# Experts' product and two of Strassen's products moved; VectorE takes GpSimd's elementwise work

### Which function is being tuned?

```python
out = conv(x, weight, padding=4, groups=4) + (c @ c_weight.T)[:, :, None] + bias[None, :, None]
base = xf @ base_W.T                    # [8192,1024] x [1024,1024]
logits = xf @ gate_W.T                  # 28 experts
top_vals, top_idx = top_k(logits, 2)
gate_full[rows, top_idx] += softmax(top_vals)
h = einsum('nd,erd->ner', xf, lora_A) * (gate_full * 2.0)[:, :, None]
lora_out = einsum('ner,eor->no', h, lora_B)
x = x + base + lora_out
```

### What does the change do?

The fifth contraction step is gone from Strassen's products: a product of one quad has 12 matmuls (336 in all), and the experts' product is made apart, six matmuls of 112 rows and 512 columns for each of the 16 quarters of the output (96), from hidden values and experts' matrices that have been split for it. The products P1 (A11 B11) and P2 (A12 B21) are made inside the first phase, straight from the split tiles that the side product uses, without split copies of their own. GpSimd keeps only the constants at the start; the low parts of x, the sums S and T1 and the first low parts of B are VectorE's. The side product is copied out of PSUM by ScalarE, and the gates are computed for four tiles at once, in two batches. The convolution uses three PSUM banks where it used four, 3 of 16 biases are added by VectorE where it was 7, 14 warm-up matmuls run where there were 7, the weights come as four 1 MB quarters, and the rows of the input have buffers for three quarters instead of two.

```diff
         @block.gpsimd
         def _(pool):
-            def split_x(chunk):
-                pool.wait_ge(x_hi_ready, chunk + 1)
-                pool.tensor_tensor(x_lo[:, chunk % X_SLOTS, :], x_raw_part(chunk),
-                                   x_hi[:, chunk % X_SLOTS, :].bitcast(F32), ALU.subtract).then_inc(x_lo_by_pool, 1)
...
-            def sum_s(phase, quad):
-                def operand(p):
-                    return a_flat(p, quad)
-                if phase == P_S1T1:
-                    pool.wait_ge(y_lo_ready, CHUNKS)
-                    pool.wait_ge(g_ready, 2 * quad + 2)
...
-                pool.wait_ge(b_hi_ready, step + 1)
-                pool.tensor_tensor(b_lo[0][:, step, :], b_raw(0, step), b_hi[0][:, step, :].bitcast(F32),
-                                   ALU.subtract).then_inc(first_b_lo_ready, 1)
...
             pool.wait_ge(ident_zeroed, 1)
             pool.affine_select(out=ident[:, :], in_=ident[:, :], compare_op=ALU.not_equal, fill=1.0,
                                base=0, pattern=[[-1, P]], channel_multiplier=1).then_inc(consts_ready, 1)
-            for chunk in range(CHUNKS):
-                if chunk not in X_LO_ON_VECTOR:
-                    split_x(chunk)
-            for step in range(HSTEPS):
-                split_first_b(step)
-            for step in range(HSTEPS):
-                sum_t1(step)
-            for quad in range(QUADS):
-                sum_s(P_S1T1, quad)
-            for k in range(PRODUCTS):
...
+            def base(bank, slot, matrix, first_quad, start, stop):
+                for step in range(HSTEPS):
+                    for i, (a, b) in enumerate(((a_hi, b_hi), (a_hi, b_lo), (a_lo, b_hi))):
+                        if first_quad and b is b_lo:
+                            pe.wait_ge(b_lo_ready, matrix * HSTEPS + step + 1)
+                        elif first_quad and a is a_hi:
+                            pe.wait_ge(b_hi_ready, matrix * HSTEPS + step + 1)
+                        last = nc.tensor.matmul(bank, a[:, slot, step, :], b[:, matrix % 2, step, :],
+                                                start=(start and step == 0 and i == 0),
+                                                stop=(stop and step == HSTEPS - 1 and i == 2), skip_group_check=True)
+                return last
...
+            def lora(bank, tile, cols, start):
+                for i, (k, a, b) in enumerate((k, a, b) for k in range(2)
+                                              for a, b in ((g_hi, lw_hi), (g_hi, lw_lo), (g_lo, lw_hi))):
+                    last = nc.tensor.matmul(bank, a[0:HALF, k, tile * P:(tile + 1) * P],
+                                            b[0:HALF, k, cols], start=(start and i == 0), stop=(i == 5),
+                                            skip_group_check=True)
+                return last
+            def wait_lora_weights(cols):
+                pe.wait_ge(lw_lo_ready, 2 * cols + 2)
+            def product1(quad):
+                pe.wait_ge(y_lo_ready, GROUPS * quad + PAIR)
+                if quad >= 2:
+                    wait_biased(pe, max(c for c in range(CHUNKS) if CONV_BANK[c] == quad - 2))
+                base(ps_x[:, quad, :], 2 * (2 * quad % Y_TILES), M_B11, quad == 0, True, True).then_inc(p1_done, 1)
+            def product2(quad):
+                if quad >= 1:
+                    pe.wait_ge(p2_added, quad)
+                base(ps_y[:, 2, :], 2 * (2 * quad % Y_TILES) + 1, M_B21, quad == 0, True, True).then_inc(p2_done, 1)
+            def unit(k, bank, matrix, start, stop):
+                pe.wait_ge(a_lo_ready, k + 1)
+                last = base(bank, unit_slot(k), matrix, k % QUADS == 0, start, stop)
+                last.then_inc(unit_done, 1)
+            def product6(quad):
+                pe.wait_ge(p1_added, quad + 1)
+                unit(A_S2 * QUADS + quad, ps_x[:, quad, :], M_T2, False, True)
+            def product7(quad):
...
+            def product4(quad):
+                pe.wait_ge(l22_added, quad + 1)
+                unit(A_22 * QUADS + quad, ps_x[:, quad, :], M_T4, True, False)
+                lora(ps_x[:, quad, :], 2 * quad + 1, slice(0, BANK), False).then_inc(l21_done, 1)
...
+            def lora11(quad):
+                if quad == 0:
+                    pe.wait_ge(g_lo_ready, 2 * GATE_BATCHES)
+                    wait_lora_weights(0)
+                lora(ps_y[:, quad, :], 2 * quad, slice(0, BANK), True).then_inc(l11_done, 1)
...
+            def lora22(quad):
+                if quad == 0:
+                    wait_lora_weights(1)
+                pe.wait_ge(u3_added, quad + 1)
+                lora(ps_x[:, quad, :], 2 * quad + 1, slice(BANK, 2 * BANK), False).then_inc(l22_done, 1)
...
+            convolve(0)
+            make_bias()
+            for chunk in range(1, 6):
                 convolve(chunk)
...
-            pe.wait_ge(bias_ready, 1)
             pe.wait_ge(consts_ready, 2)
-            for tile in range(FIRST_FREE_SIDE):
-                side(tile)
-                for chunk in range(SIDE_LAG + PAIR * tile, SIDE_LAG + PAIR * (tile + 1)):
+            for quad in range(QUADS):
+                side(2 * quad)
+                product1(quad)
+                if quad < QUADS - 1:
+                    convolve(6 + GROUPS * quad)
+                product2(quad)
+                if quad < QUADS - 1:
+                    convolve(7 + GROUPS * quad)
+                side(2 * quad + 1)
+                for chunk in range(8 + GROUPS * quad, min(10 + GROUPS * quad, CHUNKS)):
                     convolve(chunk)
-                    if chunk == CHUNKS - PAIR:
-                        transpose_g(0)
-                        transpose_g(1)
...
+            for quad in range(QUADS):
+                product6(quad)
+                if quad == 1:
+                    transpose_g(0)
+            for quad in range(QUADS):
+                product7(quad)
+                if quad == 0:
+                    transpose_g(1)
+            for quad in range(QUADS):
+                lora11(quad)
+            for quad in range(QUADS):
+                lora22(quad)
+            for quad in range(QUADS):
+                product5(quad)
+            for quad in range(QUADS):
+                product3(quad)
+            for quad in range(QUADS - 1):
+                product4(quad)
+            last_product()
...
+            def copy_side(tile):
+                act.wait_ge(side_done, tile + 1)
+                nc.scalar.activation(side_sb[:, tile, :], ps_y[:, tile % 2, 0:SIDE], ACT.Copy).then_inc(side_copied, 1)
...
+            def sum_s2(quad):
+                dve.wait_ge(s1_ready, quad + 1)
+                nc.vector.tensor_tensor(room(quad, 0, 0), room(quad, 1, 0), room(quad, 0, 0), ALU.subtract
+                                        ).then_inc(s2_ready, 1)
...
+            def gate_maxima(batch):
+                for i in range(GATE_TILES):
+                    tile = batch * GATE_TILES + i
+                    dve.wait_ge(side_copied, tile + 1)
+                    nc.vector.max(mx[:, i, :], side_sb[:, tile, 0:EXPERTS]).then_inc(gate_step, 1)
...
+            def gate_hidden(batch, at):
+                dve.wait_ge(gate_step, at + GATE_STEPS)
+                if batch >= 1:
+                    dve.wait_ge(g_transposed, batch)
+                nc.vector.tensor_tensor(
+                    gh[:, :, :].rearrange("p t (e r) -> p t e r", r=RANK),
+                    side_sb[:, batch * GATE_TILES:(batch + 1) * GATE_TILES, EXPERTS:SIDE].rearrange(
+                        "p t (e r) -> p t e r", r=RANK),
+                    first[:, :, :].unsqueeze(3).to_broadcast([P, GATE_TILES, EXPERTS, RANK]), ALU.mult
+                ).then_inc(gh_ready, 1)
...
+                if chunk in (7, 11, 15):
+                    add_p1((chunk - 7) // GROUPS)
+                if chunk in (8, 12, 16):
+                    add_p2((chunk - 8) // GROUPS)
...
-                if chunk + X_AHEAD in X_LO_ON_VECTOR:
+                if chunk + X_AHEAD < CHUNKS:
                     split_x(chunk + X_AHEAD)
...
+                if chunk >= 1:
+                    split_y(chunk - 1)
...
+                if chunk in (3, 4):
+                    split_b(M_B11, 2 * (chunk - 3))
+                    split_b(M_B11, 2 * (chunk - 3) + 1)
...
+                if chunk in (6, 10, 14):
+                    sum_s1((chunk - 6) // GROUPS)
+                if chunk in (7, 11, 15):
+                    sum_s2((chunk - 7) // GROUPS)
+                if chunk in (8, 12, 16):
+                    sum_s4((chunk - 8) // GROUPS)
+                if chunk in (8, 9):
+                    sum_t1(2 * (chunk - 8))
+                    sum_t1(2 * (chunk - 8) + 1)
...
+                if chunk == 13:
+                    gate_maxima(0)
+                    gate_distances(0, 0)
+                    gate_indices(0, 0)
+                if chunk == 14:
+                    gate_weights(0, 0)
+                    gate_hidden(0, 0)
```

(248 more changed lines are left out.)

764 lines of the change are left out of this document (347 added, 417 removed).

### What does the profiler show before the change?

One profiled execution on the slowest core, in us unless ns is written; L12 is line 12 of the kernel. 1 busy time (PEld: TensorE's weight loads), 2 busy tenths in 40 slices (PEclk: granted clock), 3 DMA queues, 4 the chain that ended last, 5 costly groups with the idle time before them and its releaser, 6 DMA issues.

```text
span 184.0 us, 2841 instructions; the slowest of 8 cores (178.4 to 184.0 us)
## 1 busy us (share of the span) xinstructions
PE 160.6 (87%) x761; PEld 133.0 (72%) x761; DVE 147.0 (80%) x237; ACT 74.7 (41%) x154; POOL 65.7 (36%) x47
## 2 busy tenths in 40 slices
PE   6499899699968968199999999827999999999993
PEld 6287589489848866198888888615888888888883
DVE  3448989978898999934999999999789889788211
ACT  0749865566666070331823524500253353352000
POOL 2023962444854958300308549994000000000000
PEclk9858999999996999759999999995799999999999
DMA  5899999980000000006934453000000146512112
GB/s 116 209 285 323 315 296 282 302 281 6 4 0 5 4 0 0 0 0 141 201 122 129 105 114 105 0 0 4 0 2 0 59 114 173 155 76 105 66 61 110
DMA packets 9663, 19.63 MB, mean 107 GB/s; under 512 B 1328, under 2 KB 2096, under 8 KB 9648
## 3 DMA queue, kind: packets, MB, share of 16 engines
q1 hardware_dynamic: 9360, 19.42, 36.3%
q10 hardware_dynamic: 288, 0.04, 0.2%
HBM read 15.26 MB, written 4.19 MB: 106 GB/s over the span
## 4 chain that ended last, share of the span: by engine, by line
PE 57%; DVE 20%; issue 11%; ACT 4%; DMA 4%; SPq 1%; DVEq 1%; ACTq 0%
PE ps_y L523 28%; PE ps_x L523 18%; PE ps_y L477 6%; DVE b_lo L780 4%; DMA x_raw<-x_conv 4%; DVE y_lo L760 3%; PE ps_x L459 2%; DVE ws_lo L766 2%; ACT y_b L610 2%; DVE a_lo L774 2%; DVE gate L849 1%; DVE y_b L745 1%; DVE diff L831 1%; DVE y_raw L754 1%; PE ps_x L534 1%
## 5 line engine op out<-in xcount | busy, mean ns | idle before, releaser
L405 POOL TENSOR_TENSOR y_raw<-y_raw 128x640 f32<-128x640 f32 x16 | 31.4, 1981 | 28.2 <-DVE a_lo L774 12.9
L641 ACT ACTIVATE a_hi<-y_raw 128x640 fp32r<-128x640 f32 x28 | 20.6, 739 | 48.6 <-PE ps_x L523 25.3
L523 PE MATMUL ps_x<-b_hi,a_lo 128*128 128x512 f32 x60 | 25.0, 416 | 6.1 <-DVE b_lo L780 5.3
L780 DVE TENSOR_TENSOR b_lo<-w_raw,b_hi 128x512 fp32r<-128x512 f32 x30 | 29.5, 1000 | 0.0
L523 PE MATMUL ps_y<-b_hi,a_lo 128*128 128x512 f32 x75 | 29.5, 393 | 0.0
L523 PE MATMUL ps_y<-b_hi,a_hi 128*128 128x512 f32 x75 | 29.4, 392 | 0.0
L523 PE MATMUL ps_y<-b_lo,a_hi 128*128 128x512 f32 x75 | 29.1, 389 | 0.0
L774 DVE TENSOR_TENSOR a_lo<-y_raw,a_hi 128x640 fp32r<-128x640 f32 x28 | 26.8, 956 | 2.5 <-ACT a_hi L641 1.5
L379 POOL TENSOR_TENSOR x_lo<-x_raw,x_hi 128x516 fp32r<-128x516 f32 x13 | 19.1, 1480 | 26.9 <-ACT x_hi L596 26.9
L523 PE MATMUL ps_x<-b_lo,a_hi 128*128 128x512 f32 x60 | 24.4, 406 | 0.0
L523 PE MATMUL ps_x<-b_hi,a_hi 128*128 128x512 f32 x60 | 24.3, 405 | 0.0
(11 more groups left out here) (70 smaller groups left out, 255.0 us busy)
## 6 DMA issues: line engine op xcount, KB each, us to landing
w_raw<-w_main SPq DMA_DIRECT2D x10, 512.0 KB, 9.3
x_raw<-x_conv SPq DMA_DIRECT2D x16, 258.0 KB, 7.9
res<-x_rows SPq DMA_DIRECT2D x16, 256.0 KB, 4.5
out_rows<-res SPq DMA_DIRECT2D x15, 256.0 KB, 2.1
ws_raw<-w_side SPq DMA_DIRECT2D x2, 504.0 KB, 9.1
toep_raw<-toep SPq DMA_DIRECT2D x4, 128.0 KB, 5.4
out_rows<-res SPq DMA_DIRECT2D x2, 128.0 KB, 1.9
cond_sb<-cond_both ACTq DMA_DIRECT2D x1, 40.0 KB, 3.9
```

The costliest lines, as they stand in the source:

```text
L405: pool.tensor_tensor(out, in0, in1, op).then_inc(s_ready, 1)
L523: last = nc.tensor.matmul(bank[:, quad, :], a[:, k % A_SLOTS, s, :], b[phase % 2][:, s, :], start=(first and i == 0), stop=(i == len(produ ...
L641: nc.scalar.activation(a_split(a_hi, k), a_raw(phase, quad), ACT.Copy).then_inc(a_hi_ready, 1)
L780: nc.vector.tensor_tensor(b_lo[phase % 2][:, step, :], b_raw(phase, step), b_hi[phase % 2][:, step, :].bitcast(F32), ALU.subtract).then_in ...
```

### How fast was the old version?

| | before |
|---|---|
| measured time, median of 3 | 184.21 us (183.66 to 187.12) |
| profiled execution: its time, span of its slowest core | 185.69 us, 184.0 us |
| spans of the eight cores | 178.4 to 184.0 us |
| TensorE busy, weight loads busy | 160.6 us (87%), 133.0 us (72%) |
| VectorE busy | 147.0 us (80%), 237 instructions |
| ScalarE busy | 74.7 us (41%) |
| GpSimd busy | 65.7 us (36%), 47 instructions |
| mean granted TensorE clock of that core | 0.935 |
| HBM read, written | 15.26 MB, 4.19 MB |

### What did the forecast say?

VectorE and TensorE load the first phase, ending near 87 us; TensorE paces the second, 76 us plus 3 of transposes. Tail and first store 3, waits and low clock 3: 172, less 2 of overlap, gives 170 us, range 162 to 181.

### Faster or slower?

Change in run time: -4.9%.

The changed kernel took 175.88 us (median of 10 runs, 175.03 to 176.22) where the kernel before took 185.83 us (10 runs, 183.66 to 187.44): a ratio of 0.951, 95% interval 0.947 to 0.955. The profiled execution took 174.31 us, with a span of 172.8 us on its slowest core.

A forecast was written before the change was run, and what follows sets the result against it.

The forecast's parts named there:

- taking over GpSimd's work would be nearly free on VectorE: VectorE, with GpSimd silent: passes over 512 columns cost about 0.69 us; it gains about 35 passes (24 us) and loses the stretching.
- TensorE's stops at the seams would go: TensorE after the first phase: waits for VectorE, as 3.10 us for b_lo, stem from GpSimd; the gain comes from waits.
- The second phase: After the first phase: 240 + 96 matmuls at 0.225 us are 76 us, transposes 3; VectorE's 67 us fit beside them.
- I take 85%: the phase ends near 87 us: First phase, starting at 6 us: TensorE 66 us, VectorE 69 us, neither full as chunks go through conversions in order.
- seams and low clock: Allowance of 3 us in the sum for waits at the seams and low clock.
- TensorE's total work rises by 12 matmuls, 2.7 us: Whole kernel: TensorE gets 12 more matmuls, 2.7 us of work, while the gain comes from waits.
- The strongest contrary way: First phase with both engines loaded, three convolution banks: 70%, ends at 104 us; second keeps 5 us of waits; 191 us total.

### Why was the prediction right, and which term it mis-sized?

The outcome is faster, 0.951 (0.947 to 0.955), and 175.88 us lies within the range of 162 to 181 us, 5.9 us above the forecast of 170.

**The main cause of the gain is that GpSimd's elementwise passes are gone.** The kernel before with these passes given to VectorE, and nothing else changed, took 167.47 us, a ratio of 0.904 (0.891 to 0.916) to the kernel before: this one part by itself gives about 10%, twice the gain of the whole change. The rest of the change (P1 and P2 early, the experts' product by itself, gates in batches, the new buffers and orders) costs 8.4 us on top of it, 175.88 against 167.47. (The two were timed beside different runs of the kernel before; by their ratios to it, 0.951 and 0.904, the distance is 4.7% of it, some 9 us.) The parts are not additive: 36 GpSimd additions that serve nothing cost the changed kernel only 4.3 us, as its VectorE is less full. What the rest of the change gives while GpSimd keeps its passes was not run.

**That taking over GpSimd's work would be nearly free on VectorE: right.** The low parts of B, passes over 512 columns, took 684 ns afterwards, 693 at most, where they had taken up to 2062, and VectorE's busy time fell from 147.0 to 119.7 us. With GpSimd's passes moved alone it fell to 138.0 us in spite of 39 passes more, which puts the stretching before at 32 to 38 us. That the presence of the passes is enough, without their results, was shown by adding 44 GpSimd additions that serve nothing to the 167.5 us kernel: VectorE 26.6 us busier, 190.67 us.

The Trainium skill's page "SBUF — State Buffer", section "SBUF: two separate sides", says that VectorE and GpSimd share a pair of SBUF ports, which goes to one instruction as a whole, and that a VectorE instruction with two SBUF inputs contends for it with a GpSimd instruction that reads SBUF. The traces agree: in the kernel before b_lo, made from two tiles in SBUF, took up to 2062 ns, while no addition of one tile in PSUM and one in SBUF took more than 692 ns.

**That TensorE's stops at the seams would go: right.** The kernel before had 21 matmuls in the 13 us from 118 to 131 us, at a mean granted clock of 0.74; its longest stop there, 3.10 us, was for two low parts of B that took 3.96 us beside two GpSimd sums, and behind it, from 124 to 130 us, the granted clock was 0.50. In the changed kernel TensorE is busy for the whole of every window from 40 to 160 us.

**The second phase: right.** Predicted 79 us for 336 matmuls and the transposes; measured 79.2, from 90.96 to 170.2 us. VectorE's share there was put at 67 us and was about 51, which cost nothing, as it isn't the engine that sets the pace.

**The step that failed: "I take 85%: the phase ends near 87 us".** The forecast let VectorE's work, the larger of the two, fill 85% of the first phase: its 87 us are 6 us and VectorE's 69 us at 85%, and TensorE's 66 us would be 81% of that stretch. The phase ended at 90.96 us: VectorE's work was of the size forecast, 67.4 us busy, but in the 84.1 us since 6.9 us that is 80% (and 78% for TensorE's 66 us). The loss lies ahead of 40 us. The lines in which TensorE waited there, in the changed kernel (start, length, instruction, and in brackets the idle time before it and what ended it):

```profile
21.67 0.71 PE L401 MATMUL ps_y<-x_lo,toep_hi 128*128 128x512 f32 x2 [1.27 <-DVE x_lo L735]
...
28.22 0.47 PE L431 MATMUL ps_x<-b_hi,a_hi 128*128 128x512 f32 x1 [1.36 <-ACT b_hi L629]
29.78 0.47 PE L431 MATMUL ps_x<-b_lo,a_hi 128*128 128x512 f32 x1 [1.09 <-DVE b_lo L774]
...
37.66 0.47 PE L431 MATMUL ps_y<-b_hi,a_hi 128*128 128x512 f32 x1 [2.16 <-ACT b_hi L629]
39.23 0.47 PE L431 MATMUL ps_y<-b_lo,a_hi 128*128 128x512 f32 x1 [1.09 <-DVE b_lo L774]
```

P1 and P2 of the first quad stop for the parts of B, 5.70 us in four waits. In ScalarE's queue the high parts of B stand behind the high part of a later chunk of x and the bias of the next chunk. ScalarE's rows show it:

```profile
34.54 0.64 ACT L576 ACTIVATE x_hi<-x_raw 128x516 fp32r<-128x516 f32 x1 [2.04 <-DMA x_raw<-x_conv]
35.08 0.36 ACT L613 ACTIVATE side_sb<-ps_y 128x252 f32<-128x252 f32 x1
35.34 1.14 ACT L586 ACTIVATE y_b<-ps_x,bias 128x128 f32<-128x128 f32 x4
36.34 0.66 ACT L601 ACTIVATE a_hi<-y_raw 128x512 fp32r<-128x512 f32 x1
...
36.86 1.18 ACT L629 ACTIVATE b_hi<-w_raw 128x512 fp32r<-128x512 f32 x2
```

The high part of x at 34.54 us waits for two things that end almost together: its load, which landed at 34.40 us, and the convolution of chunk 6, which TensorE makes only behind P1 and which ended at 34.13 us. So taking away either alone leaves most of the wait. With the convolutions put ahead of P1 and P2 in TensorE's order the changed kernel took 172.53 us, 3.4 less: this order is a shown part of the missing time, and the first stop of P2 for a high part of B shrank from 2.16 to 1.50 us, now behind the load. With the x chunks loaded ahead of the other loads it took 174.00 us, 2 us less at most, and ScalarE waited 3.23 us for the convolution at the same place. Both together were not run.

**The other 3 us of the miss are the difference of span and time.** In spans the sum missed by 2.8 us only, the phase's 4 less what it had allowed for seams and low clock later on. But the sum was made in spans, and the time is above the span: 172.8 us was the span, and 1.5 us above it the profiled execution's own time (174.31), as in every execution of this kernel. The median of ten executions is 1.6 us above that, since the profiled one was the quickest. The table before had shown the first part (185.69 for 184.0), and the sum had left it out.

**"TensorE's total work rises by 12 matmuls, 2.7 us": right, and here a part of the 8.4 us.** The other part is read from the traces: by 40 us the changed kernel had made 42 matmuls of the convolution, 24 of the side product and 23 of P1 and P2, 17.8 us of work at 0.23, 0.117 and 0.23 us each; the kernel with only GpSimd's work moved had made 65 and 72, 23.4 us. 5.6 us of lateness and 2.7 of added work are 8.3, against 8.4 us in the times and 7.6 in the spans. The agreement is in part luck: the kernel with only GpSimd's work moved has stops of its own of 1.7 us between 40 and 100 us, which the changed kernel has not. That the added matmuls cost this is worked out from the trace; a kernel with the experts' product put back into the scheme was not made.

**The strongest contrary way did not come about:** a first phase at 70%, which ends at 104 us, and 5 us of waits in the second. It was 80% by the same count, and the second phase had no stop.

**What the prediction did not see** is that one part of the change, alone, gives more than all the gain. It argued that the gain is from waits that GpSimd caused, which is right, and then priced the whole change; the kernel with that part alone, from the same rows, would have been the better forecast to compare with.

### What carries over to other kernels?

Elementwise work on GpSimd is not free room beside a full VectorE: here 39 GpSimd passes stretched VectorE's by 32 to 38 us, more than the 28.5 us that VectorE itself needs for them. Where VectorE has slack it costs little (16 sums on GpSimd: 0.8 us), so look first at which engine is full, and compare the shortest and the longest duration of one and the same VectorE instruction. A change of many parts is best run part by part: here one part alone gave 10%, and the others on top of it took half of that back. Where a product is fed by conversions in order on another engine, issue ahead of it the work on which those conversions depend.

### What did the runs show of the hardware?

A GpSimd addition of 128x512 that nobody needs took 1.04 us at the shortest, and each added about 0.6 us to VectorE's busy time. VectorE instructions that read PSUM were not stretched, nor were its transposes: in the kernel before b_lo, with two inputs in SBUF, had 678, 684 and 2062 ns (shortest, median, longest), a transpose took 715 ns at most (712 without GpSimd's passes), and the addition from PSUM never more than 692:

```profile
L808 DVE TENSOR_TENSOR res<-ps_x,res x12: 678/691/692, 87.1 to 167.4; 128x512 f32<-128x512 f32 x12
L817 DVE TENSOR_TENSOR res<-ps_y,res x11: 678/691/692, 95.0 to 177.7; 128x512 f32<-128x512 f32 x11
```

But two inputs in SBUF are not the whole rule. In the kernel before, a cast of two columns in the gates' steps, with one input in SBUF, took 154, 169 and 1246 ns, and a step on 28 columns with one tensor and two per-row scalars took up to 1190; with the GpSimd passes moved away the longest were 171 and 300 ns. A short VectorE instruction can so wait for longer than it works.

The difference between the additions from PSUM and the rest was unexpected in its sharpness, and useful: with a GpSimd pass to place, its best company would be a VectorE pass that reads PSUM, though no run here tried that.
